# First attention: the row statistics and the running maximum of the logits taken by other operations

### What is the reference?

```python
def _layernorm(x, axis=-1, eps=1e-05):
    m = jnp.mean(x, axis=axis, keepdims=True)
    v = jnp.var(x, axis=axis, keepdims=True)
    return (x - m) / jnp.sqrt(v + eps)

def _L0_xattn_ref(input, encoded_features, Wq, bq, Wkv, bkv, Wo, bo):
    q = (input @ Wq + bq).reshape(b, tq, H, D).transpose(0, 2, 1, 3)     # H = 16 heads of D = 32
    kv = (encoded_features @ Wkv + bkv).reshape(b, tk, 2, H, D).transpose(2, 0, 3, 1, 4)
    k, v = (kv[0], kv[1])                                               # 120 keys
    scores = jnp.einsum('bhqd,bhkd->bhqk', q, k) / math.sqrt(D)
    attn = jax.nn.softmax(scores, axis=2)                               # over the queries
    out = jnp.einsum('bhqk,bhkd->bhqd', attn, v)
    return out.transpose(0, 2, 1, 3).reshape(b, tq, H * D) @ Wo + bo

def _L0_ffn_ref(x, Wg, bg, We, be):
    probs = jax.nn.softmax(x @ Wg + bg, axis=-1)
    idx = jnp.argmax(probs, axis=-1)
    p = jnp.take_along_axis(probs, idx[..., None], axis=-1)[..., 0]
    e_idx = idx % We.shape[0]                                           # 8 experts
    ...

x = x + jnp.tanh(g_xattn[0]) * _L0_xattn_ref(_layernorm(x, axis=-1), ctx_1024, ...)
x = x + jnp.tanh(g_ffn[0]) * _L0_ffn_ref(_layernorm(x, axis=-1), ...)
x = x + jnp.tanh(g_xattn[1]) * _L1_xattn_ref(_layernorm(x, axis=-1), ctx_1024, ctx_1024, ...)
x = x + jnp.tanh(g_ffn[1]) * _L1_ffn_ref(_layernorm(x, axis=-1), ...)
```

### What does the change do?

Three things. The logits were added to their bias in one VectorE operation and their maximum was taken in a second one (MAX8); now one operation adds and keeps the running maximum. The statistics of the attention's rows were taken by two VectorE operations on each tile; now the sum of a row comes with the addition that makes it, GpSimd turns it into minus the mean, and ScalarE squares the centred rows with a running sum. GpSimd's normalizing of tile i then stands behind the mean of tile i + 1. The square of tile 3 stands in ScalarE's next iteration, behind the copy of the second routed tile.

```diff
@@ scalar engine
+            def square_of(b, odd, i):
+                n = TILES * b + i
+                act.wait_ge(S["mean1_made"], n + 1)
+                wait_apart(act, S["squared1"], n - 1, passed)
+                act.activation(square1[:, i % 2], x1[:, odd, i, 0:D], ACT.Square, bias=minus_mean1[:, i:i + 1],
+                               accum_out=square_sum1[:, i:i + 1]).then_inc(S["squared1"], 1)
...
                 if route:
                     routed_hi(r, 1)
+                    square_of(p, 1 - odd, 3)
...
                 if route:
                     gate_mass(p, 3)
+                if attend:
+                    square_of(b, odd, 0)
+                    square_of(b, odd, 1)
                 if attend and not prefetch:
-                    for e in HI[:3]:
-                        expert_hi(e)
+                    expert_hi(HI[0])
+                    expert_hi(HI[1])
+                if attend:
+                    square_of(b, odd, 2)
+                if attend and not prefetch:
+                    expert_hi(HI[2])
@@ vector engine
             def gate_logits(uses, b, i):
                 n, bank = uses["gate", i]
-                dve.wait_ge(S["sum_ready"], n + 1)
-
                 wait(dve, S["massed"], TILES * b + max(i - 1, 0))
-                dve.tensor_tensor(logits[:, i % 2, :], sums[:, bank, :], bg_row[:], ALU.add
-                                  ).then_inc(S["sum_done"], 1)
+                wait_apart(dve, S["sum_ready"], n + 1, passed)
+                dve.tensor_tensor_reduce(logits[:, i % 2, :], sums[:, bank, :], bg_row[:], 1.0, -FAR, ALU.add, ALU.max,
+                                         accum_out=best[:, i:i + 1]).then_inc(S["sum_done"], 1)
                 return n + 1
 
             def gate_best(b, i, logits_at):
-                n = TILES * b + i + 1
                 wait_apart(dve, S["sum_done"], logits_at, passed)
-                dve.max(best[:, i, :], logits[:, i % 2, :]).then_inc(S["best_made"], 1)
-                dve.wait_ge(S["best_made"], n)
-                dve.tensor_scalar(minus_best[:, i:i + 1], best[:, i, 0:1], -1.0, None, ALU.mult
+                dve.tensor_scalar(minus_best[:, i:i + 1], best[:, i:i + 1], -1.0, None, ALU.mult
                                   ).then_inc(S["best_turned"], 1)
-                dve.max_index(best_at[:, i, :], best[:, i, :], logits[:, i % 2, :]).then_inc(S["best_found"], 1)
+                dve.max_index(best_at[:, i, :], best[:, i:i + 1].broadcast_to([P, 8]), logits[:, i % 2, :]
+                              ).then_inc(S["best_found"], 1)
...
                 dve.wait_ge(S["x_biased"], TILES * b + i + 1)
+                if i == 0:
+                    wait_apart(dve, S["xn1_ready"], TILES * b, passed)
                 dve.scalar_tensor_tensor(x1[:, odd, i, 0:D], sums[:, bank, :], consts["gates"][:, 0:1], x[odd][:, i, :],
-                                         ALU.mult, ALU.add).then_inc(S["sum_done"], 1)
-                if i == 0:
-                    wait(dve, S["xn1_ready"], TILES * b)
-                dve.wait_ge(S["sum_done"], n + 1)
-                dve.bn_stats(stats1[:, i, :], x1[:, odd, i, 0:D]).then_inc(S["stats1_made"], 1)
-                wait_apart(dve, S["stats1_made"], TILES * b + i + 1, passed)
-                dve.bn_aggr(moments1[:, i, :], stats1[:, i, :]).then_inc(S["moments1_made"], 1)
+                                         ALU.mult, ALU.add, accum_out=row_sum1[:, i:i + 1]).then_inc(S["sum_done"], 1)
@@ gpsimd
+            def mean_routed(uses, b, i):
+                wait_apart(pool, S["sum_done"], uses["back", i][0] + 1, passed)
+                pool.tensor_scalar(minus_mean1[:, i:i + 1], row_sum1[:, i:i + 1], -1.0 / D, None, ALU.mult
+                                   ).then_inc(S["mean1_made"], 1)
+
             def normalize_routed(b, odd, i):
                 n = TILES * b + i + 1
-                wait_apart(pool, S["moments1_made"], n, passed)
-                pool.tensor_scalar(spread1[:, i:i + 1], moments1[:, i, 1:2], EPS, None, ALU.add).then_inc(S["spread1_made"], 1)
-                pool.tensor_scalar(minus_mean1[:, i:i + 1], moments1[:, i, 0:1], -1.0, None, ALU.mult).then_inc(S["mean1_turned"], 1)
+                wait_apart(pool, S["squared1"], n, passed)
+                pool.tensor_scalar(spread1[:, i:i + 1], square_sum1[:, i:i + 1], 1.0 / D, EPS, ALU.mult, ALU.add
+                                   ).then_inc(S["spread1_made"], 1)
                 pool.wait_ge(S["spread1_made"], n)
                 pool.tensor_tensor(x1[:, odd, i, D:D + 1], spread1[:, i:i + 1], half[:, 0:1], ALU.pow).then_inc(S["istd1_made"], 1)
-                pool.wait_ge(S["mean1_turned"], n)
                 pool.wait_ge(S["istd1_made"], n)
...
                 if attend:
+                    mean_routed(s, b, 0)
                     for i in range(TILES):
+                        if i + 1 < TILES:
+                            mean_routed(s, b, i + 1)
                         normalize_routed(b, odd, i)
```

More of the change, by code:

```diff
@@ L30 @@
 EPS = 1e-5
+FAR = 3.0e38
 SCORE_SCALE = HEAD ** -0.5
@@ L627, in attend_and_route @@
         x1 = mem.sbuf("x1", [P, 2, TILES, ROW])
-        stats1, moments1 = mem.sbuf("stats1", [P, TILES, 6]), mem.sbuf("moments1", [P, TILES, 2])
-        spread1, minus_mean1 = mem.sbuf("spread1", [P, TILES]), mem.sbuf("minus_mean1", [P, TILES])
+        row_sum1, square_sum1, spread1, minus_mean1 = [mem.sbuf(n, [P, TILES]) for n in (
+            "row_sum1", "square_sum1", "spread1", "minus_mean1")]
+        square1 = mem.sbuf("square1", [P, 2, D])
         xn1 = mem.sbuf("xn1", [P, TILES, D])
@@ L632, in attend_and_route @@
         logits = mem.sbuf("logits", [P, 2, D])
-        best, minus_best = mem.sbuf("best", [P, TILES, 8]), mem.sbuf("minus_best", [P, TILES])
+        best, minus_best = mem.sbuf("best", [P, TILES]), mem.sbuf("minus_best", [P, TILES])
         best_at = mem.sbuf("best_at", [P, TILES, 8], U32)
@@ L652, in attend_and_route @@
             "k_loaded0", "k_loaded1", "v_loaded", "filled", "scales_kept", "sum_ready", "sum_done", "turn_ready", "turn_done", "x_hi", "q_hi", "scored", "shifted", "weighed", "inverted", "v_ready", "out_hi",
-            "stats1_made", "moments1_made", "spread1_made", "mean1_turned", "istd1_made", "offset1_made",
-            "xn1_ready", "x1_hi", "best_made", "best_turned", "best_found", "massed", "expert_read",
+            "mean1_made", "squared1", "spread1_made", "istd1_made", "offset1_made",
+            "xn1_ready", "x1_hi", "best_turned", "best_found", "massed", "expert_read",
             "expert_made", "one_hot_made", "chance_made", "token_kept", "rank_picked", "rank_summed", "placed",
```

### Where does the old version spend its time?

One profiled execution on the slowest core, in us unless ns is written; L12 is line 12 of the kernel. 1 busy time (PEld: TensorE's weight loads), 2 busy tenths in 40 slices (PEclk: granted clock), 3 DMA queues, 4 the chain that ended last, 5 costly groups with the idle time before them and its releaser, 6 DMA issues. The chain is left out here.

```text
span 1570.5 us, 26284 instructions
## 1 busy us (share of the span) xinstructions
PE 1427.4 (91%) x7479; PEld 1047.1 (67%) x7490; DVE 1178.6 (75%) x2230; ACT 727.9 (46%) x1583; POOL 685.5 (44%) x1134
## 2 busy tenths in 40 slices
PE   7999978988999999999899998649999974999598
PEld 6888855666676776777677675437777753676365
DVE  5587635878888788888887886658777761899698
ACT  3321124534455544545344455335555532677554
POOL 0023342255234554333453332726666663454486
PEclk9999979999999999999999998869999997999799
DMA  6889750111112122101122103457787856664055
GB/s 208 241 283 319 246 187 9 44 67 73 39 42 72 66 72 72 66 19 66 66 72 72 45 34 135 154 176 219 233 229 227 233 169 212 202 211 115 31 204 202
DMA packets 105732, 213.40 MB, mean 136 GB/s; under 512 B 9728, under 2 KB 24064, under 8 KB 105664
## 3 DMA queue, kind: packets, MB, share of 16 engines
q1 hardware_dynamic: 94864, 176.96, 36.3%
q0 software_dynamic: 10800, 35.60, 5.8%
HBM read 132.34 MB, written 80.19 MB: 135 GB/s over the span
## 5 line engine op out<-in xcount | busy, mean ns | idle before, releaser
L943 ACT ACTIVATE attend_weights<-attend_score,attend_shift 120x512 f32<-120x512 f32 x256 | 172.8, 693 | 67.5 <-DVE attend_shift L1059 67.4
L1305 POOL TENSOR_SCALAR attend_spread<-attend_moments 128x1 f32<-128x1 f32 x64 | 17.0, 266 | 415.6 <-DVE attend_moments L1152 414.4
L925 ACT ACTIVATE attend_x_t_hi<-attend_turns 128x512 fp32r<-128x512 f32 x128 | 74.8, 600 | 189.0 <-PE attend_turns L782 188.9
L1059 DVE TENSOR_REDUCE attend_shift<-attend_score 120x4 f32<-120x2048 f32 x64 | 146.1, 2284 | 3.7 <-PE attend_score L819 3.7
L1031 DVE TENSOR_TENSOR attend_x_t_lo<-attend_turns,attend_x_t_hi 128x512 fp32r<-128x512 f32 x128 | 86.6, 688 | 54.4 <-ACT attend_x_t_hi L925 53.3
L119 PE MATMUL experts_sums<-expert_w,experts_x_t_lo 128*128 x284 | 120.0, 423 | 0.7 <-DVE experts_x_t_lo L1453 0.3
L121 PE MATMUL experts_sums<-expert_w,experts_x_t_hi 128*128 x284 | 112.9, 398 | 0.0
L120 PE MATMUL experts_sums<-expert_w,experts_x_t_hi 128*128 x284 | 112.9, 397 | 0.0
L119 PE MATMUL attend_sums<-wg_hi,attend_x_t_lo 128*128 128x512 f32 x256 | 106.7, 417 | 5.2 <-DVE attend_x_t_lo L1031 5.2
L119 PE MATMUL attend_sums<-attend_x_t_hi,wq_lo 128*128 128x512 f32 x256 | 106.5, 416 | 1.4 <-DVE attend_x_t_lo L1031 1.4
L119 PE MATMUL attend_sums<-wo_hi,attend_out_t_lo 128*128 128x512 f32 x256 | 103.9, 406 | 2.7 <-DVE attend_out_t_lo L1052 2.7
(11 more groups left out here) (281 smaller groups left out, 3986.3 us busy)
## 6 DMA issues: line engine op xcount, KB each, us to landing
experts_x<-routed SPq DMA_DIRECT2D x71, 258.0 KB, 3.6
experts_bias<-in_L_ffn_be SPq DMA_DIRECT2D x71, 256.0 KB, 4.1
x<-results SPq DMA_DIRECT2D x16, 1028.0 KB, 7.8
attend_x<-in_x SPq DMA_DIRECT2D x16, 1024.0 KB, 5.6
out_x<-x SPq DMA_DIRECT2D x32, 512.0 KB, 2.8
raw<-in_x SPq DMA_DIRECT2D x8, 1024.0 KB, 8.3
prepare_raw<-in_x SPq DMA_DIRECT2D x8, 1024.0 KB, 7.5
expert_raw<-in_L_ffn_We SPq DMA_DIRECT2D x8, 1024.0 KB, 6.7
```

What stands on the lines that cost most here:

```text
L925: act.activation(out, turns[:, bank], ACT.Copy).then_inc(S[done], 1)
L943: act.activation(weights[0:KEYS, m % 2, g, :], score[0:KEYS, g, :], ACT.Exp, bias=shift[0:KEYS, m % 2, g:g + 1], accum_out=total[0:KEYS, m ...
L1059: dve.tensor_reduce(shift[0:KEYS, m % 2, :], score[0:KEYS], AX_X, ALU.max, negate=True).then_inc(S["shifted"], 1)
L1305: pool.tensor_scalar(spread1[:, i:i + 1], moments1[:, i, 1:2], EPS, None, ALU.add).then_inc(S["spread1_made"], 1)
```

### How long did it take before?

| what | value |
|---|---|
| time, median of three (lowest to highest) | 1562.54 us (1555.75 to 1563.16) |
| the profiled execution: its own time, span | 1572.39 us, 1570.5 us |
| busy share of the span: TensorE, VectorE, ScalarE, GpSimd | 91%, 75%, 46%, 44% |
| from 500 to 600 us: busy TensorE, VectorE, ScalarE, GpSimd | 98.42, 81.89, 51.24, 39.93 us |
| from 600 to 700 us: the same | 98.98, 81.01, 49.48, 41.89 us |
| from 700 to 800 us: the same | 94.04, 81.48, 46.02, 39.69 us |
| granted TensorE clock in these three (1.00 is full) | 1.00, 1.00, 0.97 |
| L1069 on VectorE (values times share), shortest, median, longest | 291, 293, 7035 ns |
| L1150 (statistics of a tile of 128 x 512) on VectorE, mean | 694 ns |

### What was predicted before the run?

The prediction took TensorE to bound the stage and summed 4 us (VectorE's shorter work) + 21 us (three stalls gone) - 4 us (costs) to about 21 us less: 1541 us, range 1526 to 1558.

### What happened to the run time?

Faster: a run takes 0.93% less time than it did.

The changed kernel takes 1546.51 us (median; 1541.67 to 1552.63) against 1562.95 us (1549.66 to 1575.68) for the kernel before: ratio 0.9907, 95% interval 0.9887 to 0.9927, so 0.9% faster, some 14.5 us by the ratio and 16.4 us by the medians. The executions of the kernel before lie 26 us apart, those of the changed kernel 11 us. The profiled execution of before took 1572.39 us, 9 us over that median.

A forecast was written before the change was run, and what follows sets the result against it.

The forecast's parts named there:

- TensorE bounds the stage: From 600 to 700 us TensorE is busy 98.98 of 100 us; 1.55 us less VectorE work per tile returns perhaps 4 us.
- The stall's mechanism and its price: VectorE's product (L1069), once 7.04 us, is held until GpSimd's bias addition ends; each stall costs TensorE about 7 to 8 us.
- How many stalls: About four long stalls of L1069 in the profile, three in a timed run; their going saves 21 us.
- GpSimd moves, VectorE comes earlier: GpSimd's scatter and next-batch normalizing slide some 4 us, VectorE reaches L1069 almost 1 us earlier, so the stalls go.
- The costs set against it: About 2 us in the last iteration (squares behind expert copies), plus little TensorE idle at second routed tile's transposes; 4 us off.
- The way to a slower kernel: Second routed tile 0.5 us late; third values' product, 12 us later, meets GpSimd's moved operations: 1572 us; slower had chance 0.07.

### Why was the prediction nearly right, and where its size was off?

**Main cause.** The changed kernel takes 1546.51 us instead of 1562.95 us (0.9907, interval 0.9887 to 0.9927), 14.5 us less by the ratio and 16.4 us by the medians. Of this, 10 to 13 us come from a collision that no longer happens: in the kernel before, VectorE's product of values and shares (two tiles in SBUF, 0.29 us) was in some iterations held up for 3.6 to 7.0 us, until GpSimd had normalized the next batch and added a bias row to it. With only one wait added to the kernel before, so that GpSimd starts that run behind the product, and no work taken from VectorE, the kernel took 1549.93 us instead of the 1565.60 us of the kernel before beside it (0.9908, interval 0.9892 to 0.9924). The two ratios come from two sets of executions and are equal, so the small rest is read from the medians, which are 3.4 us apart, and from the loop's period, the distance between two starts of the one-hot operation, which VectorE does once in each iteration. Where no long stall falls into it, a period is 46.29 us before, 46.27 us with the added wait and 45.93 us in the changed kernel, so 4.4 to 4.6 us over 13 periods are VectorE's shorter work. The 10 to 13 us are what this leaves: 14.5 less 4.4, and 16.4 less 3.4.

**TensorE bounds the stage.** The prediction read that from 98.98 us busy in 100, and gave VectorE's shorter work only some 4 us for 1.55 us in each of 64 tiles, about 99 us of work. Right: VectorE's busy time fell by 120 us, 27 of them stalls, and the ordinary periods gave back 4.6 us. TensorE's waits in the trace say where (who waited for whom, us in total, times, longest). The kernel before, from 400 to 700 us:

```profile
PE attend_score L819 <- DVE attend_q_lo L1045: 3.1, 7, 0.5
```

In the changed kernel the same stretch holds only this wait:

```profile
PE attend_sums L120 <- DVE attend_out_t_lo L1069: 1.2, 6, 0.3
```

The low part of the queries had stood behind two maxima of the logits in VectorE's order. With only the maximum taken together with the addition, the ordinary period is 46.02 us. With only the statistics moved to ScalarE and GpSimd it is 46.21 us (a mean over 13 periods), 0.08 us less than before.

**The stall's mechanism and its price.** The prediction took the 7.04 us product for one held up by GpSimd. Right: in the trace of the kernel before, the four long ones end at 287.07, 337.95, 391.12 and 767.97 us, and GpSimd's last bias additions at 286.93, 337.79, 390.97 and 767.81 us, always 0.14 to 0.16 us earlier. It said 7 to 8 us for each; the periods with the later three are 7.1, 5.8 and 7.6 us too long. The cost goes through TensorE's order, as this row of the kernel before shows: its transposes wait for the low part of the attention's output, which stands behind the product on VectorE.

```profile
769.28 1.12 PE L782 MATMUL attend_turns<-ident,attend_xn 128*128 128x128 f32 x4 [4.96 <-DVE attend_out_t_lo L1052]
```

From 768 to 778 us the granted clock is then 0.66, so part of it at the lower level (1.2 instead of 2.4 GHz). Of the 7.6 us of this period, 4.96 us are the idle time in the row; that the other 2.6 us are the clock's is an estimate, as no run separates the two. On what held the product, the Trainium skill's page "SBUF — State Buffer", section "Who interferes with whom", says that a VectorE instruction with two SBUF inputs contends with a GpSimd instruction that reads SBUF, because its second input comes through the shared read interface. The trace agrees: the product, which has two such inputs, was held; the operations beside it that read PSUM and one SBUF tile kept their 0.68 to 0.69 us within the same runs of GpSimd.

**How many stalls.** This step was mis-sized. The prediction counted four stalls in the profiled execution, took three of them for a timed one, and multiplied by 7: 21 us. But the first of the four, 3.61 us long, is almost free: with GpSimd held back by the added wait the loop's first one-hot operation starts only 1.2 us earlier (308.44 against 309.60 us). And the profiled execution was one of the longest, 1572.39 us where the median is 1562.95. The two stalls at 331 and 385 us and the cheap one make 1.2 + 7.1 + 5.8 = 14.1 us in place of 21. That is what holding GpSimd back brought: 13.0 us against the median of 1562.95 us, 15.7 us against the 1565.60 us beside it; the fourth, at 761 us, costs 7.6 us and is most of what the profiled execution had over the median. That the timed executions had just the first three wasn't seen in a trace; it is read from these sums. So 1541 us was forecast and 1546.5 us came.

**GpSimd moves, VectorE comes earlier.** The prediction had GpSimd's normalizing slide by some 4 us, as the last tile's square stands behind a copy on ScalarE, and VectorE come almost 1 us earlier. Measured from the start of the one-hot operation, the normalizing went from 20.98 to 24.65 us (3.7 later) and the product from 22.08 to 21.31 us (0.8 earlier). Right, and the product was never met again from the second iteration on. But that this move is what took the stalls away is shown for the kernel before (by the added wait) and not for the changed one: when in the changed kernel the scattering was done one iteration later, GpSimd met the product again in all 14 iterations, the product took 0.41 to 0.79 us each time, no long stall came in the loop, and the kernel took 1546.41 us.

**The costs set against it.** The prediction took off 4 us: about 2 us in the last iteration, where squares wait behind expert copies, and a little idle time in each iteration at the transposes of the second routed tile. From 400 to 700 us no wait of TensorE for the routed rows shows, so the second of these was not there. The first fits what the traces show, of one execution each. The last two periods together became 0.6 us shorter (83.07 to 82.48 us), but that is a net: with only the logits' maximum changed they are 80.43 us, so the statistics cost about 2 us there beside it (0.5 us when they are changed alone, 83.59 us). In the last iteration of the changed kernel TensorE waits for the normalized rows:

```profile
970.50 1.12 PE L784 MATMUL attend_turns<-ident,attend_xn 128*128 128x128 f32 x4 [5.29 <-POOL attend_xn L1328]
```

At the loop's start the first one-hot operation comes at 310.16 us, 0.6 us later than in the kernel before although the first stall is gone, and 1.7 us later than with GpSimd held back. The cause of this was not traced, and these too are single executions.

**The way to a slower kernel.** It was said that the product for the third group of heads, 12 us after the second, might fall into GpSimd's moved operations. It missed them by 1.3 us: in an iteration of the changed kernel GpSimd ends at 480.64 us and the third product starts at 481.98 us.

**What stays open.** Why one meeting costs 0.2 us and another 6. In the kernel before 4 of 14 meetings were long; with only the logits' maximum changed 1 of 14, in the changed kernel with the scattering one iteration later 0 of 14. The distance from the start of the normalizing doesn't tell them apart: in the kernel before, the product that started 1.08 us behind it was held up long and three that started 1.07 us behind it were not. Either half of the change avoids most long stalls, the statistics by moving GpSimd out of the way, the logits in a manner that these runs don't explain. The two halves' single gains (0.9918 and 0.9876) can't be added for that reason: both remove the same stalls. Nor is it shown that the statistics' half is worth having once the stalls are gone. The kernel with only the logits' maximum changed has a span of 1548.5 us with one period 7.1 us too long, so without that stall it would be at about 1541 us, an estimate from one execution, where the span of the changed kernel is 1546.7 us. The logits' half together with the added wait was not run.

### What carries over to other kernels?

Before pricing a change by the work that it takes from an engine, compare the longest duration of each VectorE instruction with its median: an SBUF product of 0.29 us with a longest of 7.04 us pointed to 10 to 13 us, where more than 90 us of work taken from VectorE gave back some 4.6 us. One wait that starts GpSimd's long run behind such a product brought 0.9% here, with no work changed. And where executions of one kernel lie 26 us apart, count the stalls of a timed execution by its time, not by the one execution that was profiled.

### What did the runs show of the hardware?

- VectorE's product of two SBUF tiles that meets a run of GpSimd operations on SBUF either gets in at about the end of the GpSimd instruction under way (39 times, 0.41 to 1.01 us instead of 0.29; each GpSimd instruction of the run takes about 0.77 or 1.28 us) or waits for the whole rest of the run (5 times, 3.61 to 7.04 us), with nothing between. The preparation shows the same with 120 x 512 operations of two SBUF tiles, 0.69 to 0.73 us when nothing holds them: beside GpSimd's adding of the bias row they took 1.77 us five times, 5.17 us in the kernel with only the logits' maximum changed, and 5.24 us in the one with the scattering one iteration later. The Trainium skill's page "SBUF — State Buffer", section "SBUF: two separate sides", says that whoever starts first has the shared pair for the whole instruction. The short meetings agree with that; in the five long ones the product stayed held over three to seven GpSimd instructions, more than the one under way, and here the measurement decides.
- It goes the other way round too: in the last iteration of the changed kernel a GpSimd operation of 128 x 1, 0.23 us as a rule, took 2.20 us, beside a VectorE subtraction of two SBUF tiles that had started 0.17 us ahead of it and took 2.29 us.
- The short meetings cost the kernel nothing: 14 of them in a row, periods of 45.9 us as without any.
- An addition of 128 x 512 from PSUM with a running maximum took 691 ns against 684 ns without, and one with a running sum 751 ns against 749 ns; reading the accumulated value is a record of 83 ns behind it. ScalarE's square with a running sum took 727 ns and 197 ns for the reading.
